# Convolution matrices over time read from padded lines in DRAM, and means over time taken two pairs at a time

## The chip, the cores and the metric

One Trainium2 chip, all 8 cores. Each pair of cores takes one video of 8 frames (56 x 56 pixels, 96 channels); a core keeps four of the eight frames, and the odd core of a pair runs the frames in reverse order. The cores do not exchange data. The metric is the device time of the slowest core, in microseconds (us).

## The reference

Two metaformer blocks on x of shape (32, 56, 56, 96). Block 0 mixes with a focal convolution and then runs a quantised feed-forward layer; block 1 mixes with a gated 5 x 5 convolution and runs another. The change touches the focal convolution of block 0 only:

```python
xt = x.reshape(B, T, H, W, C).transpose(0, 2, 3, 1, 4).reshape(B * H * W, T, C)   # T = 8
xt = xt @ w_ft + b_ft
ctx_t, gates_t = (xt[..., :C], xt[..., C:])
ctx_all_t = jnp.zeros_like(ctx_t)
for l, k in enumerate([k_t0, k_t1]):              # 3 taps, 5 taps, one filter per channel
    ctx_t = gelu(dwconv1d(ctx_t, k))
    ctx_all_t = ctx_all_t + ctx_t * gates_t[..., l:l + 1]
ctx_all_t = ctx_all_t + gelu(jnp.mean(ctx_t, axis=1, keepdims=True)) * gates_t[..., L:L + 1]
mod_t = ctx_all_t @ w_ht + b_ht
...
for l, k in enumerate([k_sp0, k_sp1]):            # 3 x 3, 5 x 5, one filter per channel
    ctx = gelu(dwconv2d(ctx, k))
    ctx_all = ctx_all + ctx * gates[..., l:l + 1]
...
out = q * mod * mod_t
return out @ w_proj + b_proj
```

## The kernel before

The program is written by hand, engine by engine: SyncE (SP) issues the DMAs, TensorE (PE) multiplies, ScalarE (ACT), VectorE (DVE) and GpSimd (POOL) do the rest. On each engine the order is the order of the code; engines wait for each other by semaphores. The helper `turns` runs a `turn(k, ...)` for consecutive k, and in a turn each step is called with its own index (`k + 2`, `k - 1`), so that different engines work on neighbouring indices at a time.

There are four stages, one after the other; at their borders every engine waits for all work of the stage before (`after_A`, `after_B`, ...).

- Stage A, 28 turns, one for two rows of pixels. SP loads x (`load_x`, 336 KB, four buffers; a load waits for the transposes of the row four before it) and stores q (`store_q`, two buffers, so that ACT's `q_out` of row n waits for the store of row n - 2). DVE takes the statistics of a row three turns ahead (`bn_a`), ACT and POOL normalise, PE transposes (`tr_a`) and projects (`s_ctx`, `t_ctx`, `q`), ACT and DVE copy out of PSUM. In turns 5, 8, 11 and 14 ACT issues `copy_strips`, a copy from DRAM to DRAM that lays a line of filter taps out 16 times, each row of it shifted. In turns 22 to 24 SP issues `load_bands` for the first three quads (groups of four channels) of stage B.
- Stage B, 48 turns, one for each pair of channels: the two convolutions over space and the two over time, as products with matrices that hold the taps. The matrices over space (`b_w0`, `b_w1`) are read from the shifted copies, four channels in a DMA, three buffers; POOL clears their edges (`cut_w0`, `cut_w1`, in every second turn). The matrices over time (`b_wt`, 128 x 128 for each channel and layer) are made by DVE in `make_wt`: two multiplications per pair of a table of taps (`tmix`, loaded in stage A by the eight DMAs of `load_tmix`) with a block of the identity (`lanes`). In a turn PE runs `s1` (first convolution over space), `t2` and `t1` (second and first over time), `s2` (second over space) and `tm` (mean over time). `tm` multiplies with a matrix of only 64 columns; its two products go to the two halves of the PSUM partitions. ACT takes the gelus, POOL shifts and gates (`shift`, `prod_t1`, `prod_t2`), DVE gates and sums.
- Stage C, 28 turns: products, projection, feed-forward layer 0. Then the gated convolution G (24 quads) and feed-forward layer 1.

Lines of the profile that the text speaks of: PE L493 `tr_a`, L518 `t_ctx`, L555 and L556 `s1`, L564 `t2`, L542 `t1`, L572 `s2` (and the same helper in G), L592 `tm`. DVE L292 statistics, L961 `t_out`, L995 and L998 `make_wt`, L1034 `sum_t`. ACT L762 `q_out`, L822 `gelu_t2`. POOL L325 `cut_w0`/`cut_w1`, L1197 `shift`, L1207 `prod_t1`, L1217 `prod_t2`. SP L352 `load_x`, L356 `store_q`, L364 bands, L414 `load_tmix`.

Of the kernel before, what the change touches and what calls it, by code (L numbers as in the profile page):

```python
# [18 lines left out]
ALU = mybir.AluOpType  # L19
# [40 lines left out]
COPIES = 16  # L60
EDGE = 4
# [5 lines left out]
def metaformer(nc, x, strips, frame_taps, weights, ffn_weights_in, constants, out):  # L67
    q_dram = nc.dram_tensor("q_scratch", (R, C, HALF), F32).ap()
    copies = [nc.dram_tensor(f"strip_copies{i}", (COPIES, LINE[i]), F32).ap() for i in range(len(KINDS))]

# [19 lines left out]
    consts = place("consts", [TP, TP + OWNP + TPOS + EDGE], F32)  # L90
    ident, tmean, lanes = consts[:, 0:TP], consts[:, TP:TP + OWNP], consts[:, TP + OWNP:TP + OWNP + TPOS]
    edges = consts[0:POS, TP + OWNP + TPOS:]
    ident8 = place("ident8", [POS, POS], FP8)
    tmix = place("tmix", [TP, 2, T, C], F32)
# [20 lines left out]
    b_w1 = place("b_w1", [POS, BANDS, 4, PITCH[1]], F32)  # L115
    end = [cursor[0]]
# [27 lines left out]
    b_wt = place("b_wt", [TP, 2, 2, 2, T, TPOS], F32)  # L144
# [26 lines left out]
    c_wh = tmix[0:CG + 1, 0, 0:OWN, :]  # L171
# [5 lines left out]
    with ExitStack() as ctx:  # L177
        def sem(name):
            return ctx.enter_context(nc.semaphore(name))
# [6 lines left out]
        B_T1, B_S1, B_T2, B_S2, B_TM = 0, 1, 2, (3, 5), (4, 6)  # L186
# [14 lines left out]
        s_gate_in, s_tmix_in = sem("gate_scale_loaded"), sem("tmix_loaded")  # L201
# [29 lines left out]
        b_wt_made = sem("b_wt_made")  # L231
# [115 lines left out]
        def _(sp):  # L347
# [62 lines left out]
            def load_tmix(t):  # L410

                reach = frame_taps.shape[1]
                src = bass.AP(tensor=frame_taps.tensor, offset=(T - 1 - t) * C, ap=[[0, TPOS], [reach * C, 2], [1, T * C]])
                sp.dma_start(tmix[TPOS * t:TPOS * t + TPOS].rearrange("p i t c -> p i (t c)"), src).then_inc(s_tmix_in, 16)  # L414

            def turn(k, a):
                a(load_x, k + 4)
                a(store_q, k - 1)
                if k == 2:
                    with nc.allow_non_contiguous_dma(reason="two numbers to a partition, once"):  # L420
                        sp.dma_start(gate_in[:], ffn_weights_in[0][:, FFN_COLS:]).then_inc(s_gate_in, 16)
                if 4 <= k < 4 + T:
                    load_tmix(k - 4)
                if k == BANDS_FROM:

                    sp.wait_ge(s_quant, 4)
                    sp.wait_ge(s_bq, 4)
                    sp.wait_ge(s_copied[0], 32)
                    sp.wait_ge(s_copied[1], 32)
                if BANDS_FROM <= k < BANDS_FROM + BANDS:  # L430
                    load_bands(k - BANDS_FROM)
# [27 lines left out]
        def _(pe):  # L459
# [76 lines left out]
            def t1(p):  # L536
                pe.wait_ge(b_wt_made, p + 1)
                pe.wait_ge(b_tx_in, p + 1)
                if p > 0:
                    pe.wait_ge(b_g1t, p)  # L540
                for g in range(2):
                    mm = nc.tensor.matmul(ps[:, B_T1, NT * g:NT * g + NT], b_wt[:, p % 2, 0, g].rearrange("p t j -> p (t j)"),  # L542
                                          b_tx[:, p % 2, g, :], start=True, stop=True)
                mm.then_inc(b_t1, 1)
# [41 lines left out]
            def tm(p):  # L586

                pe.wait_ge(b_g2t, p + 1)
                if p - 1 > 0:
                    pe.wait_ge(b_outt, p - 1)  # L590
                for g in range(2):
                    mm = nc.tensor.matmul(ps[OWNP * g:OWNP * g + OWNP, B_TM[p % 2], 0:NT], tmean[:], g2t[:, p % 2, g, :], start=True, stop=True)  # L592
# [126 lines left out]
        def _(act):  # L719
# [104 lines left out]
            def gelu_t3(p):  # L824
                act.wait_ge(b_tm, p + 1)
                nc.scalar.activation(ps[:, B_TM[p % 2], 0:NT], ps[:, B_TM[p % 2], 0:NT], ACT.Gelu).then_inc(b_g3t, 1)

            def turn(k, b):
                if k in (6, 12):
                    copy_strips(2, k // 6 - 1)  # L830
                b(stage_s, k + 3)
                b(gelu_s1, k + 2)
                b(gelu_t2, k + 1)
                b(stage_t, k + 3)
                if k == -3:
                    pack_gates()
                b(gelu_t1, k + 2)
                b(gelu_s2, k + 1)
                b(gelu_t3, k)
            turns(PAIRS, 3, 0, turn)  # L840
# [90 lines left out]
        def _(dve):  # L931
# [57 lines left out]
            dve.wait_ge(s_tmix_in, 16 * T)  # L989

            def make_wt(p):

                if p - 1 > 0:
                    dve.wait_ge(b_t2, p - 1)
                nc.vector.tensor_tensor(b_wt[:, p % 2, 0],  # L995
                                        tmix[:, 0, :, pair(p)].rearrange("p t g -> p g t").unsqueeze(3).to_broadcast([TP, 2, T, TPOS]),
                                        lanes[:].unsqueeze(1).unsqueeze(1).to_broadcast([TP, 2, T, TPOS]), ALU.mult)
                nc.vector.tensor_tensor(b_wt[:, p % 2, 1],  # L998
                                        tmix[:, 1, :, pair(p)].rearrange("p t g -> p g t").unsqueeze(3).to_broadcast([TP, 2, T, TPOS]),
                                        lanes[:].unsqueeze(1).unsqueeze(1).to_broadcast([TP, 2, T, TPOS]), ALU.mult).then_inc(b_wt_made, 1)  # L1000
# [368 lines left out]
```

## Time and profile before

| | |
|---|---|
| median of 3 runs | 669.96 us (668.18 to 675.74) |
| profiled execution | 666.65 us, slowest core's span 664.7 us |
| spans of the eight cores | 650.6 to 664.7 us |
| busy, slowest core (core 1) | PE 599.4, DVE 542.3, ACT 443.6, POOL 392.5 us |
| moved by DMA | 76.33 MB, 115 GB/s on average |

The time is that of the slowest core. Busy time is an average over stages that have different limits, so the stages are read one by one. PEclk is the share of TensorE's full clock of 2.4 GHz that was granted; it has two levels, 1.0 and 0.5 (1.2 GHz). Share under DMA is the mean busy share of the core's 16 DMA engines.

### The profile page before, as it was taken

What the parts mean: (1) busy time and instruction counts of PE and PEld (TensorE: products, weight loads), DVE (VectorE), ACT (ScalarE), POOL (GpSimd) and SP (SyncE); (2) the same over time, 40 slices, a digit from 0 to 9 for tenths busy, and PEclk for the clock granted to TensorE, in tenths of its full rate; (3) what the DMA queues carried; (4) which work ended last, traced back from release to release, by engine and by line L of the source; (5) the groups of instructions that cost most, each with busy time, mean ns of one, the idle gap of its engine ahead of it and who ended that gap; (6) DMA issues with size and microseconds to landing.
All of it is one profiled execution on the core that took longest, in us unless ns stands there. A gap on an engine that the chain in (4) does not pass through costs nothing. (4 is left out here: it accounts for less than half of the span.)

```text
span 664.7 us, 14830 instructions; the slowest of 8 cores (650.6 to 664.7 us)
## 1 busy us (share of the span) xinstructions
PE 599.4 (90%) x5028; PEld 506.1 (76%) x5028; DVE 542.3 (82%) x1468; ACT 443.6 (67%) x850; POOL 392.5 (59%) x455
## 2 busy tenths in 40 slices
PE   5999999999999999999989999999968997668763
PEld 5988888888888888888868877777658997334442
DVE  4754567459999999999987999999973656999996
ACT  3653456577777777777736888888752222699895
POOL 5331234146888888888733688888887664022335
PEclk9985799999999999999999999999959999585676
DMA  6464654714665454445016622222105994012223
GB/s 180 144 182 117 183 191 138 236 48 124 187 163 148 123 128 125 124 126 129 24 42 161 180 74 73 67 72 74 33 2 138 230 236 95 1 41 54 53 53 93
DMA packets 36967, 76.33 MB, mean 115 GB/s; under 512 B 16314, under 2 KB 24954, under 8 KB 36766
## 3 DMA queue, kind: packets, MB, share of 16 engines
q1 hardware_dynamic: 36718, 69.76, 39.6%
q10 hardware_dynamic: 176, 5.64, 2.3%
q8 instruction: 41, 0.67, 0.4%
q14 instruction: 32, 0.26, 0.1%
HBM read 65.75 MB, written 15.28 MB: 122 GB/s over the span
## 5 line engine op out<-in xcount | busy, mean ns | idle before, releaser
L1259 POOL TENSOR_TENSOR spat<-spat,f_y 112x384 f32<-112x384 f32 x56 | 54.0, 965 | 76.4 <-DVE f_y L1107 76.4
L314 POOL TENSOR_TENSOR a_x<-a_x,st_rstd 112x768 f32<-112x768 f32 x28 | 41.1, 1469 | 81.3 <-DVE st_rstd L306 81.3
L642 PEld LDWEIGHTS ps<-w2q,f_h 128*128 128x128 fp8e5 x672 | 41.5, 114 | 53.4 <-issue 30.4
L642 PE MATMUL ps<-w2q,f_h 128*128 128x96 fp8e5 x672 | 48.1, 235 | 25.3 <-ACT f_y L881 21.2
L1207 POOL TENSOR_TENSOR p1t<-g1t,tgate 64x392 f32<-64x392 f32 x48 | 48.7, 1015 | 32.4 <-DVE acct L1034 21.9
L572 PE MATMUL ps<-g1s,b_w 112*112 112x108 f32 (+1 forms) x576 | 65.7, 264 | 0.7 <-DVE spat L1023 0.7
L572 PEld LDWEIGHTS ps<-g1s,b_w 112*112 112x112 f32 x576 | 61.6, 178 | 5.8 <-issue 5.8
L518 PEld LDWEIGHTS ps<-w_all,a_xB 97*128 97x128 f32 x392 | 52.8, 208 | 15.7 <-issue 15.7
L572 PE MATMUL ps<-g_x,g_w 112*112 112x108 f32 (+1 forms) x576 | 59.3, 263 | 3.1 <-POOL g_x L1289 2.0
L867 ACT ACTIVATE f_h<-ps 128x1344 f16<-128x1344 f32 x47 | 60.6, 1289 | 1.3 <-PE ps L633 0.6
L572 PEld LDWEIGHTS ps<-g_x,g_w 112*112 112x112 f32 x576 | 57.7, 178 | 4.8 <-issue 4.3
L301 ACT ACTIVATE st_rstd<-stats,cols 112x4 f32<-112x4 f32 (+1 forms) x112 | 31.0, 296 | 39.3 <-DVE stats L292 38.9
L633 PE MATMUL ps<-f_xT,w1q 96*128 96x448 fp8e5 x168 | 52.1, 428 | 3.4 <-ACT f_h L867 2.5
L518 PE MATMUL ps<-w_all,a_xB 97*128 97x99 f32 x392 | 52.5, 290 | 1.8 <-DVE second L961 1.8
L292 DVE BATCH_NORM_STATS2 stats<-spat 112x6 f32<-112x192 f32 x168 | 51.5, 348 | 1.8 <-POOL spat L1259 0.8
L1083 DVE TENSOR_SCALAR f_h<-f_h,b1q 128x448 f16<-128x448 f16 x141 | 52.1, 423 | 1.0 <-ACT f_h L867 0.9
L1040 DVE TENSOR_TENSOR second<-acct,ps 64x196 f32<-64x196 f32 x96 | 49.5, 516 | 0.7
L914 ACT ACTIVATE ps<-ps,cols,gate_in 112x448 f32<-112x448 f32 x24 | 16.7, 697 | 47.9 <-PE ps L572 47.9
L1217 POOL TENSOR_TENSOR p2t<-g2t,tgate 64x392 f32<-64x392 f32 x48 | 48.7, 1014 | 0.0
L961 DVE COPY second<-ps 128x396 f32<-128x396 f32 (+1 forms) x56 | 28.3, 515 | 21.2 <-PE ps L518 19.4
L794 ACT ACTIVATE b_tx<-second 128x392 f32<-128x392 f32 x48 | 44.6, 929 | 0.0
L1197 POOL TENSOR_TENSOR b_su<-b_su,cols 56x232 f32<-56x232 f32 x48 | 39.1, 816 | 5.5 <-ACT b_su L789 5.5
(122 smaller groups left out, 1692.3 us busy)
## 6 DMA issues: line engine op xcount, KB each, us to landing
b_w<-strip_copies SPq DMA_DIRECT2D x24, 593.2 KB, 5.6
g_w<-strip_copies SPq DMA_DIRECT2D x24, 593.2 KB, 7.8
b_w<-strip_copies SPq DMA_DIRECT2D x24, 397.2 KB, 5.3
a_x<-in_x SPq DMA_DIRECT2D x28, 336.0 KB, 3.7
q_scratch<-a_q SPq DMA_DIRECT2D x28, 168.0 KB, 2.8
c_q<-q_scratch SPq DMA_DIRECT2D x28, 168.0 KB, 2.3
c_x<-in_x SPq DMA_DIRECT2D x28, 168.0 KB, 2.3
y<-spat SPq DMA_DIRECT2D x28, 168.0 KB, 2.8
```

The source lines that it names most:

```text
L292: op = nc.vector.bn_stats(stats[:, s.slot + n % s.depth, i, :], src[:, 2 * i:2 * i + 2, :].rearrange("p t c -> p c t"))
L518: mm = nc.tensor.matmul(ps[:, A_T[h], CG * (b - lo):CG * (b - lo) + CG], a_xB[:, n % 2, TP * b:TP * b + TP], wft[:, :], start=True, stop=True)
L572: mm = nc.tensor.matmul(o[:, lo:hi], w[:, POS * (1 - off):POS * (2 - off)], rhs[:, lo + off * OWN:hi + off * OWN], start=(i == 0), stop=(i ...
L633: mm = nc.tensor.matmul(ps[:, f_bank(l, n) + m, 0:HALF], w1q[l][:, 128 * m:128 * m + 128], f_xT[:, n % DEPTH, :], start=True, stop=True)
L642: mm = nc.tensor.matmul(ps[:, F_Y, C * j:C * j + C], f_h8[:, n % 2, HALF * m + POS * j:HALF * m + POS * j + 128], w2q[l][:, m, :], start=( ...
L794: nc.scalar.activation(b_tx[:, p % 2], t_block_cols(p, TP), ACT.Copy).then_inc(b_tx_in, 1)
L867: nc.scalar.activation(h16_slot(l, n), ps[:, f_bank(l, n):f_bank(l, n) + HB, 0:HALF], ACT.Copy).then_inc(sF[l].h16, 1)
L1040: op = nc.vector.tensor_tensor(temp[0:OWNP, :, 2 * p + g], acct[0:OWNP, p % 2, g], ps[OWNP * g:OWNP * g + OWNP, B_TM[p % 2], 0:NT], ALU.add)
L1083: op = nc.vector.tensor_scalar(h16_slot(l, n)[:, m, :], h16_slot(l, n)[:, m, :], b1q[l][:, m:m + 1], 0.0, ALU.add, ALU.max)
L1207: nc.gpsimd.tensor_tensor(p1t[0:OWNP, p % 2], g1t[0:OWNP, p % 2], both(tgate[0:OWNP, 0]), ALU.mult).then_inc(b_p1t, 1)
L1217: nc.gpsimd.tensor_tensor(p2t[0:OWNP, p % 2], g2t[0:OWNP, p % 2], both(tgate[0:OWNP, 1]), ALU.mult).then_inc(b_p2t, 1)
L1259: nc.gpsimd.tensor_tensor(x_row(n), x_row(n), f_y[:, n % DEPTH], ALU.add).then_inc(sF[l].out, 1)
```

## The change

The table `tmix` and `lanes` go, and with them `load_tmix` and `make_wt`. Instead the host lays the taps over time out in two long lines (one per layer), and in turns 4 and 6 of stage A SP copies each line 16 times into DRAM (901 KB and 999 KB). `load_wt` then reads the matrices of four channels at once from these copies, each row one element further back, like `load_band` does. `load_bands` thus has four DMAs in place of two: 397 KB, 287 KB, 593 KB and 311 KB, each after its own buffer is free. POOL does not touch the new matrices. PE waits for their DMAs in `t1` and `t2` of every second pair. `tm` has three PSUM banks instead of two, and runs in every second turn for two pairs, between `t2` and `t1`; `gelu_t3` on ACT and `prod_t3` and `out_t` on DVE come one turn later.

```diff
+T_PITCH = (TP + TPOS, TP + 2 * TPOS)
+T_LINE = tuple(C * p + 2 * TP for p in T_PITCH)
...
+            def load_wt(i, q):
+
+                run = 3 * T_PITCH[i] + TP
+                line, rows = t_copies[i], TP // COPIES
+                src = bass.AP(tensor=line.tensor, offset=line.offset + TP - 1 + 4 * q * T_PITCH[i],
+                              ap=[[T_LINE[i] - rows, COPIES], [-1, rows], [1, run]])
+                sp.dma_start(b_wt[i][:, q % BANDS].rearrange("p c n -> p (c n)")[:, 0:run], src).then_inc(b_wt_in[i][q % BANDS], 16)
+
             def load_bands(q):
                 load_w0(q)
+                if 2 * (q - BANDS) + 2 > 0:
+                    sp.wait_ge(b_t1, 2 * (q - BANDS) + 2)
+                load_wt(0, q)
                 load_w1(q)
+                if 2 * (q - BANDS) + 2 > 0:
+                    sp.wait_ge(b_t2, 2 * (q - BANDS) + 2)
+                load_wt(1, q)
...
+            def copy_t(i):
+
+                sp.dma_start(t_copies[i], t_strips[i:i + 1, 0:T_LINE[i]].to_broadcast([COPIES, T_LINE[i]])).then_inc(s_t_copied[i], 16)
...
-                if 4 <= k < 4 + T:
-                    load_tmix(k - 4)
+                if k in (4, 6):
+                    copy_t(k // 2 - 2)
...
             def t1(p):
-                pe.wait_ge(b_wt_made, p + 1)
+                if p % 2 == 0:
+                    pe.wait_ge(b_wt_in[0][p // 2 % BANDS], 16 * (p // 2 // BANDS + 1))
...
                 pe.wait_ge(b_g2t, p + 1)
-                if p - 1 > 0:
-                    pe.wait_ge(b_outt, p - 1)
+                if p - 2 > 0:
+                    pe.wait_ge(b_outt, p - 2)
...
             def turn(k, b):
                 b(s1, k + 2)
                 b(t2, k + 1)
+                if k % 2 == 1:
+                    b(tm, k - 1)
+                    b(tm, k)
                 b(t1, k + 2)
                 b(s2, k + 1)
-                b(tm, k)
...
             def turn(k, b):
-                b(make_wt, k + 3)
                 b(prod_s1, k + 1)
                 b(sum_t, k - 1)
                 b(frame_sums, k)
-                b(prod_t3, k - 1)
+                b(prod_t3, k - 2)
                 b(prod_s2, k)
-                b(out_t, k - 1)
+                b(out_t, k - 2)
                 b(out_s, k)
-            turns(PAIRS, 3, 1, turn)
+            turns(PAIRS, 3, 2, turn)
```

SP's queue in turns 22 to 24 of stage A, before (b_w0 and b_w1 are the matrices over space, a_x the loads of x, q_scratch the stores of q):

```order
L364 DMA b_w0_73<-strip_copies0 112x1x908
L364 DMA b_w1_74<-strip_copies1 112x1x1356
L352 DMA a_x_82<-in_x 112x768
L356 DMA q_scratch<-a_q_85 96x448
L364 DMA b_w0_73<-strip_copies0 112x1x908
```

And in the changed kernel, from the same place:

```order
L367 DMA b_w0_73<-strip_copies0 112x1x908
L385 DMA b_wt0_75<-t_strip_copies0 128x1x560
L367 DMA b_w1_74<-strip_copies1 112x1x1356
L385 DMA b_wt1_76<-t_strip_copies1 128x1x608
L355 DMA a_x_84<-in_x 112x768
L359 DMA q_scratch<-a_q_87 96x448
L367 DMA b_w0_73<-strip_copies0 112x1x908
```

Two more DMAs, 598 KB together, stand ahead of the last load of x and of each store of q that follows a quad's bands.

PE in the middle of stage B, before, one turn and the start of the next:

```order
L555 MATMUL ps<-b_su_88,b_w0_73 112x112
L556 MATMUL ps<-b_su_88,b_w0_73 112x112
L564 MATMUL ps<-g1t_91,b_wt_86 128x196 x2
L542 MATMUL ps<-b_tx_87,b_wt_86 128x196 x2
L572 MATMUL ps<-g1s_89,b_w1_74 112x112
L572 MATMUL ps<-g1s_89,b_w1_74 112x108 x2
L572 MATMUL ps<-g1s_89,b_w1_74 112x112
L572 MATMUL ps<-g1s_89,b_w1_74 112x108 x2
L592 MATMUL ps<-g2t_92,consts_52 64x196 x2
L555 MATMUL ps<-b_su_88,b_w0_73 112x112
```

In the changed kernel (L573 and L574 are `s1`, L584 `t2`, L612 `tm`, L560 `t1`, L592 `s2`), an odd turn from its second convolution over time and the start of the even one:

```order
L584 MATMUL ps<-g1t_92,b_wt1_76 128x196 x2
L612 MATMUL ps<-g2t_93,consts_52 64x196 x4
L560 MATMUL ps<-b_tx_88,b_wt0_75 128x196 x2
L592 MATMUL ps<-g1s_90,b_w1_74 112x112
L592 MATMUL ps<-g1s_90,b_w1_74 112x108 x2
L592 MATMUL ps<-g1s_90,b_w1_74 112x112
L592 MATMUL ps<-g1s_90,b_w1_74 112x108 x2
L573 MATMUL ps<-b_su_89,b_w0_73 112x112
```

The products of 64 columns stand together for two pairs, between `t2` and `t1`, and `s2` of every turn is followed by `s1` directly.

## Rows read from the trace of the kernel before

**Rows 1.** Spans and granted clock, of two of the cores.

```profile
core 1: 664.7 us, clock 0.915
...
core 4: 650.6 us, clock 0.925
```

**Rows 2.** Stretches of core 1: length, busy PE, PEld, DVE, ACT, POOL, PEclk, DMA share, GB/s.

```profile
46.00:73.30 27.30, 27.30 (x120) 23.81 (x119) 12.38 (x44) 8.81 (x20) 6.47 (x5) 0.50 0.46 140
...
115.00:130.00 15.00, 15.00 (x126) 13.24 (x125) 8.43 (x22) 8.07 (x18) 4.65 (x4) 1.00 0.94 274
...
155.00:320.00 165.00, 164.56 (x1289) 143.26 (x1288) 163.09 (x404) 128.64 (x283) 139.16 (x162) 1.00 0.49 135
```

**Rows 3.** The same of core 3, at the end of its stage A.

```profile
118.00:131.00 13.00, 13.00 (x59) 11.68 (x59) 3.22 (x6) 4.05 (x9) 1.34 (x2) 0.50 0.42 118
```

**Rows 4.** PE in order of time, stage B: start, duration, line, operands.

```profile
262.71 1.40 PE L572 MATMUL ps<-g1s,b_w 112*112 112x112 f32 x12
...
266.82 1.34 PE L572 MATMUL ps<-g1s,b_w 112*112 112x112 f32 x12
268.09 0.55 PE L592 MATMUL ps<-g2t,consts 128*64 128x196 f32 x4
268.57 0.45 PE L555 MATMUL ps<-b_su,b_w 112*112 112x112 f32 x2
...
269.45 0.84 PE L564 MATMUL ps<-g1t,b_wt 128*128 128x196 f32 x4
270.13 0.83 PE L542 MATMUL ps<-b_tx,b_wt 128*128 128x196 f32 x4
270.88 0.32 PE L572 MATMUL ps<-g1s,b_w 112*112 112x112 f32 x1
```

**Rows 5.** The chain that ended last, in G: start, duration, what.

```profile
501.53 23.84 PE ps L572 x240
```

**Rows 6.** DVE's groups from 155 to 320 us: busy us, mean ns, idle before.

```profile
L998 DVE TENSOR_TENSOR b_wt<-tmix,consts 128x256 f32<-128x256 f32 x41 | 24.4, 594 | 0.0
...
L995 DVE TENSOR_TENSOR b_wt<-tmix,consts 128x256 f32<-128x256 f32 x41 | 17.1, 417 | 0.1
```

**Rows 7.** Waits from 200 to 300 us: total us, times, longest us.

```profile
POOL p1t L1207 <- DVE acct L1034: 8.6, 7, 1.2
```

**Rows 8.** The page's DMA issues: count, KB each, median us to landing.

```profile
a_x<-in_x SPq DMA_DIRECT2D x28, 336.0 KB, 3.7
q_scratch<-a_q SPq DMA_DIRECT2D x28, 168.0 KB, 2.8
```

**Rows 9.** DMAs issued from 113 to 131 us, in the same columns.

```profile
q_scratch<-a_q SPq DMA_DIRECT2D x5, 168.0 KB, 5.1
a_x<-in_x SPq DMA_DIRECT2D x1, 336.0 KB, 6.4
```

**Rows 10.** The load of x issued at 34.5 us, in the same columns.

```profile
a_x<-in_x SPq DMA_DIRECT2D x1, 336.0 KB, 8.4
```

**Rows 11.** PE in order of time, stage A, with the idle time before.

```profile
44.72 2.08 PE L518 MATMUL ps<-w_all,a_xB 97*128 97x99 f32 x14 [1.23 <-DVE second L961]
```

**Rows 12.** ACT in order of time, end of stage A.

```profile
131.93 0.54 ACT L762 ACTIVATE a_q<-ps 96x448 f32<-96x448 f32 x1 [0.21 <-PE ps L500]
```

**Rows 13.** SP in order of time, end of stage A and stage B.

```profile
125.45 10.42 SPq L356 DMA_DIRECT2D q_scratch<-a_q  x4
...
264.14 10.25 SPq L364 DMA_DIRECT2D b_w<-strip_copies  x4
```

**Rows 14.** POOL in order of time, stage B.

```profile
206.27 0.55 POOL L325 TENSOR_TENSOR b_w<-b_w,consts 112x80 f32<-112x80 f32 x1 [0.35 <-DMA b_w<-strip_copies]
...
270.42 1.02 POOL L325 TENSOR_TENSOR b_w<-b_w,consts 112x48 f32<-112x48 f32 x1
```

**Rows 15.** DMAs issued from 210 to 300 us, in the columns of rows 8.

```profile
b_w<-strip_copies SPq DMA_DIRECT2D x11, 593.2 KB, 5.5
```

**Rows 16.** The page's DMA queues: packets, MB, share of 16 engines (q10: ACT's).

```profile
q10 hardware_dynamic: 176, 5.64, 2.3%
```

More of the change, by code:

```diff
@@ L64, with metaformer @@
 DEPTH = 4
-def metaformer(nc, x, strips, frame_taps, weights, ffn_weights_in, constants, out):
+def metaformer(nc, x, strips, t_strips, weights, ffn_weights_in, constants, out):
     q_dram = nc.dram_tensor("q_scratch", (R, C, HALF), F32).ap()
+    t_copies = [nc.dram_tensor(f"t_strip_copies{i}", (COPIES, T_LINE[i]), F32).ap() for i in range(2)]
     copies = [nc.dram_tensor(f"strip_copies{i}", (COPIES, LINE[i]), F32).ap() for i in range(len(KINDS))]
@@ L89, in metaformer @@
     wh = w_all[:, WIDTHS[2]:WIDTHS[3]]
-    consts = place("consts", [TP, TP + OWNP + TPOS + EDGE], F32)
-    ident, tmean, lanes = consts[:, 0:TP], consts[:, TP:TP + OWNP], consts[:, TP + OWNP:TP + OWNP + TPOS]
-    edges = consts[0:POS, TP + OWNP + TPOS:]
+    consts = place("consts", [TP, TP + OWNP + EDGE], F32)
+    ident, tmean = consts[:, 0:TP], consts[:, TP:TP + OWNP]
+    edges = consts[0:POS, TP + OWNP:]
     ident8 = place("ident8", [POS, POS], FP8)
-    tmix = place("tmix", [TP, 2, T, C], F32)
+    c_wh = place("c_wh", [CG + 1, OWN, C], F32)
     cols = place("cols", [POS, 4], F32)
@@ L115, in metaformer @@
     b_w1 = place("b_w1", [POS, BANDS, 4, PITCH[1]], F32)
+    b_wt = [place(f"b_wt{i}", [TP, BANDS, 4, T_PITCH[i]], F32) for i in range(2)]
     end = [cursor[0]]
@@ L200, in metaformer @@
         s_load_a, s_load_f, s_const_in = sem("w_loaded"), sem("ffn_w_loaded"), sem("consts_loaded")
-        s_gate_in, s_tmix_in = sem("gate_scale_loaded"), sem("tmix_loaded")
+        b_wt_in = [[sem(f"b_wt{i}_in{u}") for u in range(BANDS)] for i in range(2)]
+        s_gate_in = sem("gate_scale_loaded")
+        s_t_copied = [sem(f"t_strips_copied{i}") for i in range(2)]
         s_copied = [sem(f"strips_copied{i}") for i in range(len(KINDS))]
@@ L838, in turn @@
                 b(gelu_s2, k + 1)
-                b(gelu_t3, k)
-            turns(PAIRS, 3, 0, turn)
+                b(gelu_t3, k - 1)
+            turns(PAIRS, 3, 1, turn)
             act.wait_ge(c_means, 1)
@@ L988, in _ @@
             after_A(dve)
[L989 to L1000, printed above, removed]
             both = lambda a, n: a.unsqueeze(1).to_broadcast([a.shape[0], 2, n])
@@ L1352 @@
         order = slice(None, None, -1 if core % 2 else 1)
-        frame_taps = np.stack([around(np.asarray(k)[order]) for k in (L0_conv_k_t0, L0_conv_k_t1)])
-        one = dict(shared, x=videos[core // 2][:, :, order], frame_taps=frame_taps)
+        t_strips = np.stack([t_line(np.asarray(k)[order], p) for k, p in zip((L0_conv_k_t0, L0_conv_k_t1), T_PITCH)])
+        one = dict(shared, x=videos[core // 2][:, :, order], t_strips=t_strips)
         maps.append({f"in_{n}": np.ascontiguousarray(np.asarray(v)) for n, v in one.items()})
```

38 lines of the change are left out of this document (18 added, 20 removed).

## The prediction

> **What bounds the kernel now.** The time is that of the slowest core, so I look at the cores first: core 1 needs 664.7 us, core 4 needs 650.6 [rows 1]. Then the stretches. In the middle of stage B two engines are full: PE 164.56 of 165 us, DVE 163.09 [rows 2]. "Full" is to be doubted for PE, so I read its starts. Two turns go from 262.71 to 270.88, 8.17 us. What PE needs of that, if nothing keeps it waiting, is put together from starts: `s2` to `tm` 1.27, `tm` to `s1` 0.48, `s1` to `t2` 0.88, `t2` to `t1` 0.68 and `t1` as much as `t2`, 3.99 a turn, 7.98 for two [rows 4]. So PE waits only 0.19 us in two turns. The list of waits has POOL, whose shift and cleared matrices PE needs, waiting for DVE's sum for up to 1.2 us [rows 7]. DVE has no idle time ahead of `make_wt` [rows 6]. So in B, DVE and PE are both nearly the bound, and DVE's relief alone can give no more than those 0.19 us.
>
> Stage A is bound by PE too, 15.00 of 15 us busy near its end [rows 2], and by what it loses to late data. On core 1, TensorE was granted 0.50 of its clock from 46.0 to 73.3 us: 120 matmuls in 27.3 us, where at the full clock 126 take 15.0 [rows 2]. Those 27.3 us did the work of 14.3, and 13 us are nearly all of the 14.1 that core 1 is behind core 4. What stood ahead of that fall: a load of x that landed after 8.4 us [rows 10] where the median is 3.7 [rows 8], and PE idle for 1.23 us behind DVE, which was held by it [rows 11]. Stage A therefore tolerates late loads up to some point between 6.4 us (the load near its end, which left PE at 15.00 of 15 [rows 2, 9]) and 8.4.
>
> **The change part by part.**
>
> *`make_wt` goes.* Two instructions of 417 and 594 ns per pair [rows 6], 48 pairs: 48.5 us of DVE. All of it lies beside PE's work. What it opens is PE's waiting, 0.19 us in two turns, provided that nobody else is late. POOL's next turn: from its clearing at 262.3 to the next at 270.42 [rows 14] it has 8.2 us, of which it waited 1.2 for DVE [rows 7], so it needs 7.0. ACT was busy 128.64 of 165 us [rows 2], 6.4 in two turns. DVE without 2.0 needs about 6.1. All are below 7.7.
>
> *Means in twos.* In G, 240 matmuls of the kind of `s2` take 23.84 us, 99 ns each [rows 5]. Twelve would be 1.19; ahead of `tm` they take 1.27, 0.08 more. Eight of `s1` would be 0.79; behind `tm` they take 0.88, 0.09 more. `tm` itself takes 0.48 [rows 4]; its four go two by two into the halves of PSUM, and two passes at `t2`'s 0.17 are 0.34, so 0.14 more. A mean costs 0.31 us beyond its columns. In twos the entry and the exit come once: 0.08 + 0.09 and about half of the 0.14 are saved, 0.24 us in two turns.
>
> From the trace, then, two turns go from 8.17 to 7.98 - 0.24 = 7.74 at best. With 47 turns from the first mean to the last, 23.5 x 0.43 = 10 us. The other end: DVE's waits come back as others, and only the means save, 23.5 x 0.24 = 5.6; and nothing if the bands come too late (below). I take 8, nearer to the upper end, since PE's own row is the one that sets it.
>
> The Trainium skill, "TensorEngine Tiling (Array Packing)", Key Properties, says that changing the tiling mode drains the engine. If all of the 0.31 were such draining, a second mean would cost only its columns, 0.31 would be saved and B would gain 12 us, not 10. The rows put part of it between the two passes of one mean, where no mode changes, so I keep 0.24.
>
> *The matrices' loads in stage B.* 598 KB per quad more, beside 990. The engines were 0.49 busy [rows 2]; 1.6 times that, in a shorter time, is 0.83. SP's order: `w0`, then a wait for `t1`, which PE runs in the same turn as `s1`, then `w1` behind `s2`, then no new wait (`t2` is done before `s2`). So the added wait holds back nothing. The row with a deadline is `w1`: issued at 264.14 [rows 13], cleared about 1 us after 270.42 [rows 14], 7.3 us later; it lands after 5.5 [rows 15]. In the changed kernel the deadline is at 6.9. In one place POOL already waited 0.35 us for it [rows 14]. Cost: 0 to 8 us; I put 0 here and have taken 2 off the gain above.
>
> *The first quads, at the end of stage A.* Here the added DMAs meet full queues: 0.94 busy at 274 GB/s from 115 to 130 us [rows 2]. Three quads add 1.79 MB: 6.5 us at that rate, 2.2 a quad. In SP's queue they stand ahead of the last load of x and of the stores of q, and rows show that what is issued behind bands comes later: 6.4 us against 3.7, 5.1 against 2.8 [rows 8, 9]. The last load would land after 8.6, beyond the tolerance: 1 to 2 us. The store issued at 125.45 [rows 13] took 5.1, to 130.6, and ACT's `q_out` of two rows later ran at 131.93 [rows 12], so it had 1.4 us to spare; behind three quads it comes 6.5 later, and `q_out`, `q` and `t_ctx` behind it 5.1 later. The stall of the load is within that. `after_A` then holds every engine by 5 us: this is on the path of every core. Ends: 3 us (if the extra rows run better than the mixture) and 7.
>
> The Trainium skill, "DMA: Bandwidth & Descriptors", Specifications, gives about 358 GB/s per core as HBM's limit. At that rate the three quads would take 5.0 us, and the stage would end 3.6 later, an estimate by the page. No row here comes near that rate over 15 us.
>
> *Copies in turns 4 and 6 instead of eight loads of `tmix`.* 1.90 MB. ACT's copies moved 5.64 MB in 2.3% of 664.7 us [rows 16], so 5.2 us of all engines. Removed: 8 loads of 96 KB, 0.77 MB, 2.9 us at band rate. So 2.3 us more of DMA between 28 and 45 us, where one load already took 8.4 us [rows 10]. Ends: -1 and +4; I take +1.
>
> *Tail of B.* DVE's last `prod_t3` and `out_t` come one turn later, 1.4 us, but DVE is no longer behind PE there; 0.
>
> Sum against the profiled execution: -8 + 5 + 1 = -2, 666.65 to 664.7. The median of the runs shown, 669.96, is 3.3 above that execution, as falls of the clock differ from run to run; on it -2 is **668 us**.
>
> **The rivals.**
>
> *Faster:* PE takes the whole 10 us in B, and the end of A costs 3 and the copies nothing: -7, 663. For it: no other engine is near 7.7 us. Against it: the queues are full at the end of A.
>
> *Slower, by the clock:* the late load and stores at the end of A make PE idle by over 1.2 us, as it was ahead of the fall on core 1 [rows 11], and TensorE falls to 1.2 GHz there. Core 3 shows it: 59 matmuls in 13 us [rows 3], the work of 7.0, 6 lost; as long a stretch as core 1's costs 13. It decides only if it hits the core that is last anyway: -8 + 5 + 1 + 9 = +7, 677. For it: core 3 fell at just these bands. Against it: a stage that waits for DMA loses less by a slow PE.
>
> *B does not shorten:* if the 60% more traffic lets `w1` land after 7.5 us instead of 5.5, POOL's clearing and `s1` behind it are late in every second turn, 0.6 us beyond the deadline, and B stays at 8.17. Then +6, 676. For it: the 0.35 us; against it: 17% of the engines' time is still free.
>
> That the change does not do what it says is excluded by the order: DVE has no `make_wt` left and the means stand in twos.
>
> **How the numbers follow.** Forecast 0.47 (within 1% of 669.96, about what a measurement of this kernel can tell from no change; its own range 663 to 673), faster 0.24, clock 0.17, B not shorter 0.12. The clock's rival is beyond 1% in most cases, the last in a third; the forecast's tails add little: faster by over 1% 0.24, within 1% 0.53, slower by over 1% 0.23. The range takes in B's full gain with a light end of A (658) and the clock's price (679).
>
> **What would show it.** Right: two turns of PE at 7.7 to 7.9 us; DVE with idle time ahead of its sum; DMA share about 0.8 in B; the stretch of full queues at the end of A some 6 us longer; the last `q_out` 5 us later on a core whose clock did not fall. Wrong: two turns still 8.1 with POOL waiting for bands; the last `q_out` where it was; the low clock at the end of A on most cores, which would turn the result by more than any term of the sum.

## The result, and the profile after

The changed kernel is slower: 691.15 us median (687.99 to 737.26, 6 runs) against 670.46 us (668.18 to 675.74), ratio 1.0301 with the interval 1.0247 to 1.0355. The forecast was 668.0, its range ended at 679. The profiled execution took 694.62 us. In some executions one die runs longer at a lower clock, whatever the kernel (737.26 is such a one): ratios and intervals leave these out, and as the profiled executions of e4, e5, e10 and e12 are such, of these the stages A and B are read more than the span.

Spans and clock of the cores after, beside [rows 1]; all eight lie between these two:

```profile
core 1: 664.4 us, clock 0.909
...
core 6: 692.7 us, clock 0.871
```

The core that was last before is now the first, and the spread has doubled: something hits cores unequally, and the time takes the worst. So the spans are cut at events, and the mean over the eight cores is taken, from the starts of PE's instructions in each trace: "row 16" is the start of the transposes of row 16 (counted from 0) in stage A, "row 25" likewise, "B" goes from the first `s1` to the end of the last `s2`, "rest" from there to the end. "Low" is the time at the granted clock of 0.50 ahead of the first `s1`. All in us, good to 0.1; the runs e1 to e14 are those of the next section, and their times are the medians or ratios given there.

| kernel | row 16 at | to row 25 | to first s1 | B | rest | mean span | low |
|---|---|---|---|---|---|---|---|
| before | 77.6 | 36.1 | 20.1 | 197.3 | 327.6 | 658.7 | 10.7 |
| after | 88.7 | 36.8 | 29.1 | 193.9 | 329.5 | 678.1 | 41.8 |
| e1 | 90.2 | 36.2 | 18.4 | 197.3 | 328.8 | 671.0 | 25.6 |
| e2 | 80.4 | 38.6 | 31.2 | 195.5 | 329.2 | 674.8 | 34.6 |
| e3 | 86.9 | 37.1 | 30.2 | 184.7 | 328.7 | 667.7 | 40.1 |
| e4 | 89.5 | 36.8 | 18.2 | 194.7 | 328.8 | 668.1 | 27.7 |
| e5 | 82.6 | 38.5 | 18.2 | 184.9 | 328.9 | 653.0 | 16.6 |
| e6 | 72.0 | 35.8 | 18.2 | 185.1 | 329.6 | 640.7 | 0.9 |
| e7 | 78.5 | 36.6 | 18.6 | 201.1 | 328.7 | 663.6 | 9.8 |
| e8 | 87.7 | 36.3 | 30.3 | 190.4 | 325.2 | 669.9 | 40.5 |
| e9 | 71.7 | 34.5 | 19.4 | 199.3 | 327.6 | 652.5 | 0.0 |
| e12 | 84.4 | 34.6 | 18.2 | 184.7 | 329.4 | 651.4 | 17.1 |
| e14 | 83.1 | 34.7 | 18.2 | 185.0 | 330.1 | 651.1 | 12.8 |

From before to after the mean core loses 11.1 us up to row 16, 0.7 to row 25, 9.0 to the first `s1`, and 1.9 in the rest; it gains 3.4 in B: 19.3 us.

**Up to row 16.** DMAs that core 6 issued from 27 to 46 us, in the columns of [rows 8] (the 901 and 999 KB of the change are 880.0 and 976.0 in the profile's unit of 1024 bytes):

```profile
a_x<-in_x SPq DMA_DIRECT2D x3, 336.0 KB, 15.4
t_strip_copies<-in_t_strips SPq DMA_DIRECT2D x1, 976.0 KB, 18.0
t_strip_copies<-in_t_strips SPq DMA_DIRECT2D x1, 880.0 KB, 9.1
```

The copies are in flight for 9.1 and 18.0 us, and three loads of x that were issued beside them took 15.4 in the median, where the median of before was 3.7 [rows 8] and the worst that the prediction knew was 8.4 [rows 10]. Who waits for that (core 6, 27 to 60 us, columns as in [rows 7]), and PE's `t_ctx` (L535 now) with the idle time ahead of it, as in [rows 11]:

```profile
DVE stats L295 <- DMA a_x<-in_x: 14.6, 3, 8.1
ACT st_rstd L304 <- DVE stats L295: 9.6, 4, 5.3
```

```profile
34.78 1.70 PE L535 MATMUL ps<-w_all,a_xB 97*128 97x99 f32 x14
41.43 2.44 PE L535 MATMUL ps<-w_all,a_xB 97*128 97x99 f32 x14 [2.06 <-DVE second L983]
52.02 3.28 PE L535 MATMUL ps<-w_all,a_xB 97*128 97x99 f32 x14 [0.94 <-DVE second L983]
```

The same 14 matmuls take 1.70 us at 34.78 and 3.28 at 52.02: after the wait the clock has fallen. The stores of q were late beside the copies too: in the same 33 us ACT's `q_out` waited once for a store, 6.2 us, and PE behind it 2.5. The stretches show it, and a second one behind the bands (core 6, columns of [rows 2]):

```profile
42.30:66.20 23.90, 20.49 (x90) 17.44 (x89) 8.66 (x27) 7.38 (x18) 5.41 (x4) 0.50 0.45 137
...
141.30:168.60 27.30, 25.91 (x112) 23.33 (x113) 8.02 (x18) 9.02 (x18) 2.79 (x9) 0.50 0.44 118
```

Every core has a fall that begins between 42 and 52 us and another between 123 and 142; before, [rows 2, 3] and one of 20.5 us on core 6 were the only long ones. Six cores of the changed kernel fall a third time, from a point between 78 and 91 us on, for 6.8 to 23.9 us, after load 16 of x had landed after 6.1 to 9.3 us; that load was issued beside ACT's copies of the taps over space, which the kernel before has too (e6 and e9 below).

**The end of stage A.** DMAs of core 6 from 129 to 133 us, to be held against [rows 9]:

```profile
a_x<-in_x SPq DMA_DIRECT2D x1, 336.0 KB, 10.6
...
q_scratch<-a_q SPq DMA_DIRECT2D x1, 168.0 KB, 10.3
```

Both are late. PE waits for the load, by way of DVE (core 6, 128 to 171 us, columns of [rows 7]):

```profile
DVE stats L295 <- DMA a_x<-in_x: 7.3, 1, 7.3
...
PE ps L535 <- DVE second L983: 4.7, 1, 4.7
```

On the eight cores this idle time of PE is 1.9 to 6.4 us (112 to 172 us). For a store, ACT's `q_out` waited on cores 0, 1 and 4 alone, and PE behind it 1.7 us on core 1 and 0.2 on core 4.

**Stage B.** PE of core 1, two turns, beside [rows 4] (L592 is `s2`, L584 `t2`, L560 `t1`, L612 `tm`):

```profile
255.63 1.34 PE L592 MATMUL ps<-g1s,b_w 112*112 112x112 f32 x12
...
257.59 0.84 PE L584 MATMUL ps<-g1t,b_wt 128*128 128x196 f32 x4
258.27 0.83 PE L560 MATMUL ps<-b_tx,b_wt 128*128 128x196 f32 x4
258.94 1.34 PE L592 MATMUL ps<-g1s,b_w 112*112 112x112 f32 x12
...
260.90 0.84 PE L584 MATMUL ps<-g1t,b_wt 128*128 128x196 f32 x4
261.67 0.88 PE L612 MATMUL ps<-g2t,consts 128*64 128x196 f32 x8
262.49 0.93 PE L560 MATMUL ps<-b_tx,b_wt 128*128 128x196 f32 x4
263.26 1.34 PE L592 MATMUL ps<-g1s,b_w 112*112 112x112 f32 x12
```

Two turns go from 255.63 to 263.26, 7.63 us, even less than the forecast 7.74. The turn without means takes 3.31, the one with both 4.32, so a mean now costs 0.50, where from [rows 4] it was 0.48 and 0.08 and 0.09 at its edges, 0.65. But twice B stops. Waits of core 1 from 205 to 220 us, and the DMAs issued from 198 to 210 us:

```profile
POOL b_w L328 <- DMA b_w<-strip_copies: 6.8, 2, 6.1
...
PE ps L573 <- POOL b_su L1206: 3.4, 1, 3.4
```

```profile
b_w<-strip_copies SPq DMA_DIRECT2D x2, 593.2 KB, 9.6
strip_copies<-in_strips ACTq DMA_DIRECT2D x1, 1030.5 KB
...
b_w<-strip_copies SPq DMA_DIRECT2D x1, 397.2 KB, 10.8
```

POOL waits 6.1 us for a band, PE for POOL. Ahead of the band, issued 3.3 us earlier in ACT's own queue, stands a DMA that no part of the prediction named: in turns 6 and 12 of stage B, ACT copies the taps for G from DRAM to DRAM. From 210 to 300 us, where nothing of that runs, the same bands land as before [rows 15], the share of the engines is 0.86, and PE is full (core 1):

```profile
b_w<-strip_copies SPq DMA_DIRECT2D x11, 593.2 KB, 5.6
```

```profile
230.00:300.00 70.00, 70.00 (x587) 64.67 (x587) 62.87 (x146) 55.65 (x130) 52.00 (x74) 1.00 0.86 210
```

### The profile page after: what moved, and what is told of

Its sections match the earlier page's. It is cut to its first block and busy times, and to the rows that moved or that the text cites. A ratio compares the mean times of both kernels' runs of the same rounds, so it can differ in the third digit from the quotient of the medians.

```text
span 692.7 us, 14776 instructions; the slowest of 8 cores (664.4 to 692.7 us)
## 1 busy us (share of the span) xinstructions
PE 616.4 (89%) x5028; PEld 528.0 (76%) x5028; DVE 516.2 (75%) x1372; ACT 436.4 (63%) x850; POOL 367.3 (53%) x455
## 5 line engine op out<-in xcount | busy, mean ns | idle before, releaser
L535 PEld LDWEIGHTS ps<-w_all,a_xB 97*128 97x128 f32 x392 | 61.9, 239 | 25.1 <-issue 25.1
L664 PE MATMUL ps<-w2q,f_h 128*128 128x96 fp8e5 x672 | 49.2, 238 | 23.5 <-ACT f_y L903 19.4
L535 PE MATMUL ps<-w_all,a_xB 97*128 97x99 f32 x392 | 61.8, 323 | 7.8 <-DVE second L983 7.8
L592 PE MATMUL ps<-g1s,b_w 112*112 112x108 f32 (+1 forms) x576 | 64.3, 261 | 0.0
L592 PEld LDWEIGHTS ps<-g1s,b_w 112*112 112x112 f32 x576 | 63.7, 178 | 0.0
L592 PE MATMUL ps<-g_x,g_w 112*112 112x108 f32 (+1 forms) x576 | 59.9, 267 | 3.0 <-POOL g_x L1298 2.4
L592 PEld LDWEIGHTS ps<-g_x,g_w 112*112 112x112 f32 x576 | 59.0, 182 | 3.9 <-issue 3.4
L295 DVE BATCH_NORM_STATS2 stats<-a_x 112x6 f32<-112x192 f32 x112 | 32.1, 348 | 30.1 <-DMA a_x<-in_x 30.1
L983 DVE COPY second<-ps 128x396 f32<-128x396 f32 (+1 forms) x56 | 28.3, 515 | 30.5 <-PE ps L535 29.3
```

The lines of the kernel that those rows point to most:

```text
L295: op = nc.vector.bn_stats(stats[:, s.slot + n % s.depth, i, :], src[:, 2 * i:2 * i + 2, :].rearrange("p t c -> p c t"))
L535: mm = nc.tensor.matmul(ps[:, A_T[h], CG * (b - lo):CG * (b - lo) + CG], a_xB[:, n % 2, TP * b:TP * b + TP], wft[:, :], start=True, stop=True)
L592: mm = nc.tensor.matmul(o[:, lo:hi], w[:, POS * (1 - off):POS * (2 - off)], rhs[:, lo + off * OWN:hi + off * OWN], start=(i == 0), stop=(i ...
L664: mm = nc.tensor.matmul(ps[:, F_Y, C * j:C * j + C], f_h8[:, n % 2, HALF * m + POS * j:HALF * m + POS * j + 128], w2q[l][:, m, :], start=( ...
```

## The experiments

The theory after the result: three separate delays, each by a transfer that is in the way of another (the copies of the tap lines in turns 4 and 6; four loads in a row for each of the first quads; ACT's copies for G in stage B), with falls of TensorE's clock behind the first two. The rivals stand with each run.

**e1: the copies alone, in the kernel before.**

```diff
                 if 4 <= k < 4 + T:
                     load_tmix(k - 4)
+                if k in (4, 6):
+                    copy_t(k // 2 - 2)
```

> The kernel before, with the two copies of the padded tap lines added in turns 4 and 6; nothing reads the copies, all else stays as it was. Theory (the copies hold back the loads of x): loads 9 to 12 land after 8 to 16 us in place of 3 to 8, PE's transposes 8 to 16 take 9 to 12 us longer on the mean core, most cores show the low clock from about 43 us on, and the time is 679 to 685 us against 670. Rival (the loss of the change sits in the loads of the first quads and in stage B, the copies are cheap): 669 to 673 us, transposes 8 to 16 within 3 us of the kernel before.

Measured: 685.48 us against 670.52, ratio 1.0232 (1.0153 to 1.0311). Row 16 is 12.6 us later, the other stretches move by 1.7 us at most. DMAs of its core 6 from 27 to 46 us:

```profile
a_x<-in_x SPq DMA_DIRECT2D x3, 336.0 KB, 10.7
t_strip_copies<-in_t_strips SPq DMA_DIRECT2D x1, 976.0 KB, 10.8
t_strip_copies<-in_t_strips SPq DMA_DIRECT2D x1, 880.0 KB, 9.4
```

Part of the delay fell ahead of row 8 (5.1 us), so that rows 8 to 16 took 7.5 us longer, not 9 to 12; the time is half a microsecond above its range. The rival falls: the copies alone make the kernel slower by 2.3%.

**e2: the copies line by line** (the changed kernel; each line of 56 or 62 KB in 16 pieces).

```diff
-                if k in (4, 6):
-                    copy_t(k // 2 - 2)
+                if 0 <= k - 1 < COPIES:
+                    copy_t(0, k - 1)
+                    copy_t(1, k - 1)
```

> The changed kernel, with the two copies made line by line: in each of the turns 1 to 16 SP copies one line of each (56 and 62 KB, each cut in 16 pieces of 3.5 and 3.9 KB) in place of 16 whole lines in turns 4 and 6. Theory (a whole copy is a block of 0.9 to 1.0 MB in the queue ahead of the loads of x, and spread out it hides under the tolerance of 6.4 us): loads 9 to 12 land after under 8 us, transposes 8 to 16 take some 9 to 11 us less on the mean core than in the changed kernel, time 677 to 683 us. Rival (the bytes themselves cost, however they are laid out): 687 to 693 us, the delay only spread over more turns.

Row 16 comes back to 80.4 and loads 9 to 12 land after 3 to 9 us; the theory had under 8, and two of the 32 loads (8.4 and 9.1) are above that. The time, 685.94 us (ratio 1.0240, 1.0199 to 1.0282), missed both: 5 us back, not 8 to 14. On the mean core only 3.3 of the 8.3 us are left at the end, since the clock fell later instead (34.6 us low) and the other two delays stayed.

**e3: ACT's copies for G line by line in stage B.**

```diff
-                if k in (6, 12):
-                    copy_strips(2, k // 6 - 1)
+                if 6 <= k < 6 + 2 * COPIES and k % 2 == 0:
+                    copy_g(k // 2 - 3)
```

> The changed kernel, with ACT's copies of the taps for G, which run in turns 6 and 12 of stage B (8 lines of 128 KB each), made line by line in the turns 6, 8, ... 36 of stage B, each line in 16 pieces of 8 KB. Theory (PE's stalls of 4 and 5 us in stage B come from these copies, which hold back the bands; without them two turns are 7.63 us all through): no turn of PE longer than 5 us after the first six, stage B 5 to 9 us shorter than the 193.9 us of the changed kernel, time 682 to 687 us. Rival (the bands are late by their own traffic): stalls stay or spread, B within 2 us of 193.9, time 688 to 693 us.

678.61 us, ratio 1.0144 (1.0091 to 1.0197), 3 us better than its range. B takes 184.7 us, 9.2 less than in the changed kernel and 12.7 less than before. POOL's longest wait for a band from 200 to 300 us is now

```profile
POOL b_w L328 <- DMA b_w<-strip_copies: 16.7, 13, 2.3
```

and five of the eight cores have no turn over 5 us; the other three have one or two of 5.2 to 5.7 (from `s2` to `s2`). The bands' own traffic was not what stalled B.

**e4: one load of the first quads a turn.**

```diff
-                if BANDS_FROM <= k < BANDS_FROM + BANDS:
-                    load_bands(k - BANDS_FROM)
+                if 0 <= k - (BANDS_FROM - 5) < 4 * BANDS:
+                    q, s = divmod(k - (BANDS_FROM - 5), 4)
+                    steps[s][0](*steps[s][1:], q)
```

> The changed kernel, with the twelve loads of the first three quads issued one a turn in turns 17 to 28 of stage A, not four a turn in turns 22 to 24. Theory (four loads in a row hold back the last load of x and the stores of q, and the low clock follows): load 27 of x lands after under 7 us, from PE's transpose 25 to the first s1 takes about 19 us on the mean core as in the kernel before (29 in the changed one), time 679 to 684 us. Rival (the queues are full at the end of stage A in any order): that stretch stays above 25 us, or the loads of x in turns 17 to 24 become late instead, time 688 to 693 us.

Ratio 1.0122 (1.0041 to 1.0204), from executions of 675.51 and 680.75 us. From row 25 to the first `s1` all cores need 18.2 us, less than before. The last load of x on core 1:

```profile
a_x<-in_x SPq DMA_DIRECT2D x1, 336.0 KB, 4.0
```

**e5: the three edits together.**

> The changed kernel with the three edits that were run one by one put together: the copies of the tap lines line by line in turns 1 to 16, the first quads' loads one a turn in turns 17 to 28, ACT's copies for G line by line in stage B. Theory (three separate delays by transfers that stand in the way of others, -8, -11 and -9 us on the mean core): first s1 at about 134 us on the mean core against 154.7, stage B 185 us, time 655 to 662 us. Rival (the cores that are last are so by falls of the clock that come anyway, so that the gains do not add): 666 to 675 us.

664.58 us median; ratio 0.9832 (0.963 to 1.0034), from executions of 655.81 and 663.29: not told from the kernel before. The first `s1` is at 139.2, not 134, and the low clock of 16.6 us is what is left. It stands beside ACT's copies of the taps over space, in turns 5 to 14, which are in the kernel before too.

**e6: these copies line by line as well,** one line of each kind a turn in turns 1 to 16.

```diff
-                if k in (5, 8, 11, 14):
-                    copy_strips(*divmod((k - 5) // 3, 2))
+                if 0 <= k - 1 < COPIES:
+                    copy_line(0, k - 1)
+                    copy_line(1, k - 1)
```

> The kernel of the run before this one, and ACT's copies of the taps over space too (in stage A, 8 lines of 86 or 129 KB in each of four turns) made line by line, one line of each kind in each of the turns 1 to 16, in 16 pieces each. Theory (the late loads of x of the kernel before, 7 to 9 us, and its falls of the clock in stage A come from these copies): no load of x after the first four above 6.4 us, under 7 us of low clock in stage A on the mean core against 10.7 in the kernel before, first s1 at 124 to 128 us on every core, time 640 to 648 us. Rival (the bytes cost the same spread out): first s1 within 3 us of the run before this one, time within 4 us of it.

648.55 us, ratio 0.9675 (0.9572 to 0.9778): faster than both kernels. Its fastest and slowest core, and core 1 in the stretch in which the clock fell before:

```profile
core 4: 645.9 us, clock 0.921
...
core 6: 636.1 us, clock 0.924
```

```profile
45.00:60.00 15.00, 15.00 (x128) 13.40 (x126) 11.63 (x41) 9.19 (x20) 5.88 (x4) 1.00 0.91 217
```

Low clock in stage A is gone (0.9 us on the mean core), and the cores lie within 9.8 us, where it was 14.1 before and 28.3 after. Three things missed by a little: the time is half a microsecond above its range, the first `s1` of one core is at 129.1, and some loads of x still take 6.6 to 7.6 us, most of them beside the bands.

**e9: the same edit in the kernel before.**

> The kernel before, with ACT's copies of the taps over space in stage A made line by line in 16 pieces, one line of each kind in each of the turns 1 to 16; nothing of the change. Theory (the late loads of x and the falls of the clock in stage A of the kernel before come from these copies): no load of x from 9 to 24 above 6.5 us, low clock in stage A under 7 us on the mean core, first s1 at 125 to 129 us on nearly every core against 133.9, time 656 to 662 us. Rival (the falls come from the bands or by themselves): first s1 132 to 136, time 667 to 672 us.

662.96 us, ratio 0.9904 (0.9871 to 0.9937): no low clock, row 16 at 71.7, the first `s1` at 125.6. So the falls of the kernel before came from these copies. The time is 1 us above its range, since B grew by 2.0: on four cores turns beside ACT's copies for G, still whole, now take 5 to 9 us; and one load of x between 9 and 24 took 7.4 us, where none was to be above 6.5.

e9 is also what e6 has to be held against, to see what the change itself is worth: 648.55 us against 662.96, both without the falls of the clock in stage A, is 14.4 us. Nearly all of it is B, 185.1 against 199.3, of which some 2 are e9's stalls by the copies for G.

**e7 and e8: the two parts of the change in stage B.** e7 is the kernel before with the means in twos; e8 is e3 with the means in ones.

```diff
+                if k % 2 == 1:
+                    b(tm, k - 1)
+                    b(tm, k)
                 b(t1, k + 2)
                 b(s2, k + 1)
-                b(tm, k)
```

> The kernel before, with the means over time in twos and three banks as in the change, and the matrices still made by VectorE. Theory of the prediction (a second mean behind the first saves 0.24 us in two turns of PE, and VectorE follows): two turns 7.9 us, stage B 190 to 193 us against 197.3, time 663 to 667 us. Rival (VectorE, busy 163 of 165 us, is the bound of stage B, and what PE saves it waits): two turns 8.1 to 8.2, stage B 196 to 198 us, time 668 to 673 us.

> The changed kernel with ACT's copies for G line by line, and the means one in each turn in two banks as in the kernel before: the matrices from DRAM alone, in a stage B without the two stalls (with the means in twos it took 184.7 us on the mean core). Theory of the prediction (make_wt gone opens only PE's waiting of 0.19 us): two turns 7.95 to 8.0 us, stage B 192 to 194 us. Rival (VectorE was the bound, and its relief is the gain): two turns 7.6 to 7.7 us, stage B 184 to 187 us. The time is read from stage B alone, since stage A is that of the changed kernel: 683 to 690 us by the theory, 677 to 683 by the rival.

e7: 672.47 us, ratio 1.0053 (1.0009 to 1.0097), and B takes 201.1 us, 3.8 *more*. The rival has the time, but B misses both. Two turns take 8.42 and 8.37 us (core 1, `s2` at 255.65, 264.07 and 272.44), so B is slower throughout and not by a stall beside ACT's copies for G. VectorE is full (core 1, 240 to 300 us), and PE now has gaps:

```profile
240.00:300.00 60.00, 57.05 (x462) 50.76 (x462) 59.37 (x144) 44.20 (x103) 47.48 (x58) 1.00 0.45 120
```

So with `make_wt` there, VectorE is a bound of B, and the order in twos makes its work no shorter: the first gating over space takes 476 ns in e7, 418 in the kernel before (core 1, 200 to 300 us each, columns of [rows 6]). What lengthens it was not tried.

```profile
L1015 DVE TENSOR_TENSOR p1s<-g1s,sgate 112x224 f32<-112x224 f32 x24 | 11.4, 476 | 0.0
```

```profile
L1013 DVE TENSOR_TENSOR p1s<-g1s,sgate 112x224 f32<-112x224 f32 x24 | 10.0, 418 | 0.0
```

e8: 682.69 us (ratio 1.0165, 1.0041 to 1.0289), B 190.4 us, two turns 7.94:

```profile
255.69 1.34 PE L592 MATMUL ps<-g1s,b_w 112*112 112x112 f32 x12
...
263.63 1.34 PE L592 MATMUL ps<-g1s,b_w 112*112 112x112 f32 x12
```

The rival (all by VectorE's relief, 7.6 to 7.7) falls; B itself lies between the two. So 8.17 becomes 7.94 without `make_wt`, and 7.63 with the means in twos on top.

**e10, e11, e13, e12, e14: why the copies hold the loads back.** e10 issues them from ACT's queue; e11 copies them line by line as e2, without the division into 16 pieces in the code.

> The changed kernel, with the two whole copies of the tap lines issued by ACT, in its own queue, in ACT's turns 4 and 6, in place of SP's queue. Theory (it is the packets of 56 and 62 KB, of which every one of the 16 engines gets one and is held for some 5 us by each, and not the place in SP's queue): loads 9 to 12 land after 8 to 16 us as in the changed kernel, transposes 8 to 16 take over 42 us on the mean core, time 684 to 694 us. Rival (the loads of x wait because they stand behind the copies in the same queue): loads 9 to 12 under 9 us, transposes 8 to 16 in 36 to 39 us, time 676 to 682 us.

> The changed kernel, with the tap lines copied one line of each a turn in turns 1 to 16, but each line in one piece (56 and 62 KB), not in 16. Theory (a piece holds one DMA engine for some 5 us, and a load of x ends with its slowest engine): loads 5 to 20 land some 5 us later than the 3 to 5 us of the changed kernel's quiet turns, beyond the tolerance of 6.4 us where both lines fall on one engine, first s1 at 155 us or later, time 688 to 720 us. Rival (only the sum of bytes in a turn counts): as with the lines cut in 16 pieces, first s1 at 150 us, time 684 to 688 us.

e10: 699.79 us median, above the range of both theories, but with a single execution to compare (699.48 us), so it is read from stage A: rows 8 to 16 take 45.8 us on the mean core, as in the changed kernel (45.1), and on core 2 from 27 to 46 us:

```profile
a_x<-in_x SPq DMA_DIRECT2D x4, 336.0 KB, 10.5
t_strip_copies<-in_t_strips ACTq DMA_DIRECT2D x1, 976.0 KB, 12.5
```

Another queue does not help. The Trainium skill, "DMA: Bandwidth & Descriptors", section "Queues, rings and completion order", says that the queues of SP and ACT are rings on the same 16 engines; the run agrees.

e11 told nothing new (688.76 us, ratio 1.0272, 1.0194 to 1.0351, row 16 at 81.3): of the 1426 packets from 27 to 46 us on its core 3, 25 are over 8 KB, fewer than the 30 of ACT's queue q10. The trace has SP's packets for these lines at 3520 and 3904 bytes: the lines of 56 and 62 KB were cut in 16 on their way all the same, and it was e2 once more.

```profile
DMA packets 1426, 3.97 MB, mean 209 GB/s; under 512 B 285, under 2 KB 714, under 8 KB 1401
...
q10 hardware_dynamic: 30, 0.98, 16.4%
```

e12 is e6 with the two copies whole again, in 16 packets each; e13 and e14 are the changed kernel and e12 with the copies in the same turns in 256 pieces of 3.5 and 3.9 KB:

```diff
+                line, piece = t_copies[i], T_LINE[i] // 16
+                ... ap=[[piece, 16], [T_LINE[i], COPIES], [1, piece]]
```

> The kernel with all copies by line and one band a turn, which took 648.6 us, with the two copies of the tap lines whole again in SP's turns 4 and 6. Theory (the two copies alone hold every engine 5 us twice, and loads 9 to 11 land after over 8 us even with nothing else in the way): transposes 8 to 16 take 35 to 40 us against 30.7, time 654 to 662 us. Rival (the loss came from the collision with ACT's copies in the same turns, which are now small): transposes 8 to 16 within 2 us of 30.7, time 646 to 652 us.

> The changed kernel, with the two copies still whole in SP's turns 4 and 6, but each as 256 pieces of 3.5 or 3.9 KB in place of 16 of 56 or 62 KB. Theory A (the size of a piece holds the DMA engines): loads 9 to 12 under 9 us, P of the sixteenth row's transposes at 80 to 83 us on the mean core as with lines spread over turns (80.4), time 683 to 687 us. Theory B (0.9 to 1.0 MB at once ahead of the loads of x, in whatever pieces): loads 9 to 12 still 9 to 16 us, the sixteenth row at 86 to 90 us as in the changed kernel (88.7), time 688 to 694 us.

> The kernel with all of ACT's copies by line, one band a turn and the two whole copies in SP's turns 4 and 6, which took 661.7 us, with these two in 256 small pieces each, in the same turns. Theory A (size of a piece): the sixteenth row's transposes at 72 to 76 us on the mean core, as with lines spread over turns (72.0), time 647 to 652 us. Theory B (bytes at once): at 82 to 86 us (84.4 with large pieces), time 657 to 664 us.

e12: 661.68 us, ratio 0.9877 (0.9827 to 0.9926), 13 us above e6, with row 16 12.4 us later: the two copies cost that with no other large copy near. e13: 692.73 us, row 16 at 87.3. e14: 662.92 us, ratio 0.9869 (0.9793 to 0.9946), row 16 at 83.1. So it is theory B: 0.9 to 1.0 MB at once is in the way, in pieces of either size. e12 on core 3 and e14 on core 1, 27 to 46 us:

```profile
a_x<-in_x SPq DMA_DIRECT2D x3, 336.0 KB, 10.5
t_strip_copies<-in_t_strips SPq DMA_DIRECT2D x1, 976.0 KB, 13.3
t_strip_copies<-in_t_strips SPq DMA_DIRECT2D x1, 880.0 KB, 10.6
```

```profile
a_x<-in_x SPq DMA_DIRECT2D x3, 336.0 KB, 14.4
t_strip_copies<-in_t_strips SPq DMA_DIRECT2D x1, 976.0 KB, 16.0
t_strip_copies<-in_t_strips SPq DMA_DIRECT2D x1, 880.0 KB, 13.2
```

## Why the prediction was wrong

- **Copies in turns 4 and 6, +1 (-1 to +4): the step that failed.** Measured alone: 15 us (e1), and 13 in an otherwise clean kernel (e12 against e6). It was priced as bytes, by the share of the engines that ACT's copies had [rows 16], 5.2 us less 2.9, and laid beside the other work. Two things were wrong. The rate of ACT's copies did not hold: the 32 packets of the new copies, their times in the trace added up, held the 16 engines for 8.0 to 10.2 us a core, not 5.2, and a copy was in flight for 7 to 18 us. And the loads of x next to them had no slack left: the prediction's own [rows 10] showed one at 8.4 us, beyond the tolerance that its first part had bounded by 6.4 and 8.4. From there on a late microsecond is PE's, and the clock follows.
- **End of stage A, +5 (3 to 7).** The place was right and the load late as forecast (8.6; 7.9 to 12.5 measured), but not the path: the prediction let the store of q hold `q_out`, `q` and `t_ctx` by 5.1 us, with the load's stall of 1 to 2 us hidden within that. It was the load that held PE, for 1.9 to 6.4 us, and the store did so on two cores, by 1.7 us at most. That the term, 9.0 on the mean core, comes near the 7 of its range is in part luck: a fall of the clock is in it too. The rival of the clock happened here as well, on every core, and e4 gives back all of it.
- **Stage B, -8.** Two turns are 7.63 (7.74 forecast at best), and 23.5 x 0.54 = 12.7 is what e3 measures. Of that, `make_wt` gave 0.23 in two turns (0.19 forecast) and the means 0.31 (0.24 forecast): one mean's whole excess of 0.31 went, also the 0.14 between its passes, which had been counted by half. The Trainium skill, "TensorEngine Tiling (Array Packing)", Key Properties, says that a change of the tiling mode drains the engine. The 0.31 that the prediction worked out by that rule came nearer than its choice from the rows. But the changed kernel kept only 3.4 of the 12.7. The bands' landing was taken from a median, and ACT's two copies in stage B were not looked up: bands that landed after 5.6 us left PE full, bands that landed after 9.6 and 10.8 stopped it. The deadline of 6.9 itself was not measured. In [rows 14] the wait of 0.35 us shows how little room there was.
- **"Only the means save" as a lower bound of 5.6** was no bound: alone they made B 3.8 us longer (e7). VectorE's 163.09 of 165 us [rows 2] should have been believed.
- **Tail of B, 0:** from the last `s2` to stage C's first transpose 8.3 us before and 8.2 after, mean core.
- **Rivals.** The clock's (677) had the mechanism but only one of the two places. "B does not shorten" named the wait for bands, and laid it to their own traffic, which e3 refutes. None had the copies of turns 4 and 6.
- **What is not accounted for:** 1.9 us of the rest, where the clock falls at other times in every execution. Of the 20.8 us that the first `s1` came later, at most (41.8 - 10.7) / 2 = 15.5 are the clock's; how much PE would have waited anyway in that time wasn't separated.

## What to carry to other kernels

A transfer is not priced by its bytes but by the deadline of what it stands beside: list every DMA of *all* queues that is in flight with it, and the slack of each, and where a row already shows one over its deadline, expect the new time to go onto the path: here 8 to 10 us of the engines cost 13 to 15. A preparation that has dozens of turns' time belongs in small portions, one a turn, and loads for the next stage likewise; that alone turned +3% into -3%, though 1 point of it was there to be had without the change (e9). And a change with two parts that relieve two full engines is to be looked at as a whole: here one part alone made its stage longer.

## What the runs showed of the hardware

- Copies from DRAM to DRAM of 901 and 999 KB, every line read from the same source, took 9.4 to 11.4 and 13.3 to 17.2 us from issue to landing, on the eight cores of e12, with only each other as copies of that size: 58 to 96 GB/s of written bytes, where bands and loads together moved 274 [rows 2]. A part of that is waiting: on core 3 the second copy was issued at 35.8 us and its first packet began at 39.8. Small packets made it no better (11.5 to 15.4 and 13.0 to 16.6 in e14). What limits the copies was not found.
- The Trainium skill, "DMA: Bandwidth & Descriptors", section "Bandwidth", advises transfers of 1 MiB and more for three quarters of the peak rate. For these copies the opposite paid: 1.90 MB in 32 DMAs of 56 and 62 KB instead of two DMAs took 13 us off the kernel (e6 against e12), since the rate of the copies mattered to nobody and the loads beside them had deadlines.
- Late loads were followed by a lower clock, at which the same 14 matmuls took 3.28 us in place of 1.70 (core 6). Every core of the changed kernel had its clock at 1.2 GHz from a point between 42 and 52 us on, after loads of x had landed late, for 3 to 24 us in one stretch; where the loads 4 to 16 of x stayed under 7.5 us on every core (e6, e9), no core fell for longer than 3.4 us in stage A.
